# Keys permuted by transposes, prelude loads and statistics by need, two feature chunks in the key loop

### What is the reference?

```python
# features = layernorm(x)
txt_proj = textual_features @ Ws;  feat_proj = features @ W
h = tanh(txt_proj[:, None, :, :] + feat_proj[:, :, None, :] + b)      # (8, 512, 77, 512)
rho = einsum('bftd,d->bft', h, w[:, 0]) + (1.0 - qm)[:, None, :] * NEG
att = softmax(rho)
txt_h = att @ textual_features
x = x + tanh(txt_h @ Wcw.T + bcw) * features + tanh(txt_h @ Wcb.T + bcb)
# second half: h = layernorm(x); every row goes to its best expert, up to CAP = 640 rows each
x = x + scatter_gather(relu(h @ w1[e] + b1[e]) @ w2[e] + b2[e]) * top_prob
```

### What does the change do?

The permutation products become transposes against the permutation matrix. Ws is loaded ahead of x, five small loads move from ScalarE's queue to the sync queue behind the third batch of x, with a semaphore of their own. The statistics of x come in the groups 0, 1, 2, (3, 4), (5, 6, 7), the last inside batch 0 of the key loop. ScalarE reads the features of batches 0 and 1 out of PSUM, the second after batch 0's tanh. The transposition of batch 0's x moves into the middle of the key projection, the bias transposition behind the key loop, and the loop body projects two chunks instead of one.

```diff
+    INLOOP = 2
...
+            sp.dma_start(Ws_sb, Ws.rearrange("(c p) e -> p c e", p=P)).then_inc(s_Ws, 16)
             load_x(0)
             sp.dma_start(W_sb[:, :, :], W.rearrange("(c p) e -> p c e", p=P)).then_inc(s_ldW, 16)
-            sp.dma_start(Ws_sb, Ws.rearrange("(c p) e -> p c e", p=P)).then_inc(s_Ws, 16)
-            for n in range(1, B):
+            for n in range(1, 3):
+                load_x(n)
+            sp.dma_start(gw_rows[:, :], gate_w).then_inc(s_ldl, 16)
+            sp.dma_start(b1rows[:, :], b1.rearrange("e (f p) -> (e f) p", p=P)).then_inc(s_ldl, 16)
...
+            for n in range(3, B):
                 load_x(n)
...
@@ block.scalar
-            act.dma_start(gw_rows[:, :], gate_w).then_inc(s_ldw, 16)
-            act.dma_start(b1rows[:, :], b1.rearrange("e (f p) -> (e f) p", p=P)).then_inc(s_ldw, 16)
...
-            act.wait_ge(s_ldw, 9 * 16)
+            act.wait_ge(s_ldw, 4 * 16)
             for c in range(DC):
...
+                if c == DC // 2 - 1:
+                    x_highs(0)
             assert f == PRE_FILLS
             act.wait_ge(s_preF, PRE_FILLS)
-            x_highs(0)
+
+            def evac_f(n):
+
+                for c in range(DC):
+                    act.wait_ge(s_ffull, n * DC + c + 1)
+                    act.activation(featT[n % 2][:, c, :], bankA[c], ACT.Copy).then_inc(s_ffree, 1)
+
+            evac_f(0)
             act.wait_ge(s_Wsplit, 2)
             x_highs(1)
             act.wait_ge(s_lnx, 3)
             normalise(2)
-            normalise(3)
             act.wait_ge(s_ctl, 1)
-            act.wait_ge(s_lnx, B - 1)
...
             for bb in range(B):
                 keys(bb, n, k0)
...
+                if bb == 0:
+                    evac_f(1)
+                    act.wait_ge(s_ffree, 2 * DC)
+                    act.wait_ge(s_lnx, 4)
+                    normalise(3)
+                    act.wait_ge(s_ldl, 5 * 16)
...
@@ block.vector
             moments(pre, [0])
             normalise(0)
-            moments(pre, [1])
...
-            moments(pre, [2, 3])
             x_lows(0)
+            moments(pre, [1])
             normalise(1)
-            moments(pre, [4])
-
-            for c in range(DC):
-                evac_f(0, c)
+            moments(pre, [2])
...
-            moments(pre, [5])
             logit_evac(0)
+            x_lows(1)
             read_raw(0)
-            x_lows(1)
             logit_evac(1)
-            moments(pre, [6])
-            moments(pre, [7])
+            moments(pre, [3, 4])
             read_raw(1)
...
-            dve.wait_ge(s_blank, 16)
-            for c in range(DC):
-                evac_f(1, c)
+            dve.wait_ge(s_ldl, 5 * 16)
             x_parts(2)
...
+                if bb == 0:
+                    moments(ep, [5, 6, 7])
...
+            dve.wait_ge(s_b1, 1)
+            dve.tensor_copy(b1T[:, :], bankL[:, 0:E * NF])
             fin = Chain(s_fin, 0)
...
@@ block.tensor
                 for c in range(DC):
-                    ins = pe.matmul(bk[:, c * T:(c + 1) * T], ctx_sb[:, n, c * P:(c + 1) * P], perm[:, n, :],
-                                    start=True, stop=True)
+                    ins = pe.transpose(bk[:, c * T:(c + 1) * T], ctx_sb[:, n, c * P:(c + 1) * P], perm[:, n, :])
                 ins.then_inc(s_preA, 1)
...
+                if c2 == DC // 2 - 1:
+                    transposed(0)
             assert f == PRE_FILLS
-            transposed(0)
             pe.wait_ge(s_Wsplit, 2)
             project(0)
...
             logit_products(0)
+            transposed(1)
             raw_logits(0)
-            transposed(1)
             logit_products(1)
             project(1)
...
                     if bb + 2 < B:
                         pe.wait_ge(s_tfree, (bb + 3) * DC)
-                        project_chunk(0)
+                        for c2 in range(INLOOP):
+                            project_chunk(c2)
                     tokens_first(kk, g)
...
                 if bb + 2 < B:
-                    for c2 in range(1, DC):
+                    for c2 in range(INLOOP, DC):
                         ins = project_chunk(c2)
                     ins.then_inc(s_ffull, DC)
...
             expert_counts(B - 1)
+            pe.wait_ge(s_lrows, B)
+            pe.transpose(bankL[:, 0:E * NF], b1rows[:, :], ident[:, :]).then_inc(s_b1, 1)
```

More of the change, by code:

```diff
@@ L82, in xattn_moe_kernel @@
         gb_row = sb("gb_row", [P, E])
+        b1rows = sb("b1rows", [E * NF, P])
         mask_i = sb("mask_i", [T, B], i32)
@@ L138, in xattn_moe_kernel @@
         perm = part(prelude, "perm", [T, B, T])
+        ctxT = part(prelude, "ctxT", [P, DC, B, T])
+        gw_rows = part(prelude, "gw_rows", [E, D])
         gate_sel = part(prelude, "gate_sel", [P, 2, P])
         gate_rows = part(prelude, "gate_rows", [P, 2, HB_ * T])
-        ctxT = part(prelude, "ctxT", [P, DC, B, T])
-        b1rows = part(prelude, "b1rows", [E * NF, P])
-        gw_rows = part(prelude, "gw_rows", [E, D])
         blank = part(prelude, "blank", [P, PAY])
@@ L149, in xattn_moe_kernel @@
         rho_rows = part(attention, "rho_rows", [P, S])
+        featT1 = part(attention, "featT1", [P, DC, S])
         z = part(attention, "z", [P, NI, T])
         pw = part(attention, "pw", [P, 2, NI, T])
-        featT1 = part(attention, "featT1", [P, DC, S])
-        part(attention, "apart_from_prelude", [P, 3008])
+        part(attention, "apart_from_prelude", [P, 1496])
         logit_rows = part(attention, "logit_rows", [P, S])
@@ L204, in xattn_moe_kernel @@
         s_Ws = sem("key_projection_loaded")
-        s_ldw = sem("small_weights_loaded")
+        s_ldw = sem("key_side_columns_loaded")
+        s_ldl = sem("gate_rows_and_biases_loaded")
+        s_b1 = sem("b1_transposed")
         s_ldW = sem("W_loaded")
@@ L316, in _ @@
                 sp.dma_start(ctx_sb[:, some, :], ctx[some].rearrange("b t d -> t b d")).then_inc(s_ctx[hf], 16)
+            sp.dma_start(Ws_sb, Ws.rearrange("(c p) e -> p c e", p=P)).then_inc(s_Ws, 16)
             load_x(0)
             sp.dma_start(W_sb[:, :, :], W.rearrange("(c p) e -> p c e", p=P)).then_inc(s_ldW, 16)
-            sp.dma_start(Ws_sb, Ws.rearrange("(c p) e -> p c e", p=P)).then_inc(s_Ws, 16)
-            for n in range(1, B):
+            for n in range(1, 3):
+                load_x(n)
+            sp.dma_start(gw_rows[:, :], gate_w).then_inc(s_ldl, 16)
+            sp.dma_start(b1rows[:, :], b1.rearrange("e (f p) -> (e f) p", p=P)).then_inc(s_ldl, 16)
+            sp.dma_start(bc_col[:, 0:1], bcw.rearrange("(a o) -> a o", a=1).broadcast_to([P, 1])).then_inc(s_ldl, 16)
+            sp.dma_start(bc_col[:, 1:2], bcb.rearrange("(a o) -> a o", a=1).broadcast_to([P, 1])).then_inc(s_ldl, 16)
+            sp.dma_start(gb_row[:, :], gate_b.rearrange("(a o) -> a o", a=1).broadcast_to([P, E])).then_inc(s_ldl, 16)
+            for n in range(3, B):
                 load_x(n)
@@ L422, in _ @@
             pool.wait_ge(s_const, 17)
-            pool.wait_ge(s_ldw, 9 * 16)
+            pool.wait_ge(s_ldl, 5 * 16)
             pool.wait_ge(s_x[B - 1], 16)
@@ L496, in _ @@
                           allow_slow_non_contiguous=True).then_inc(s_ldw, 16)
-            act.dma_start(bc_col[:, 0:1], bcw.rearrange("(a o) -> a o", a=1).broadcast_to([P, 1])).then_inc(s_ldw, 16)
-            act.dma_start(bc_col[:, 1:2], bcb.rearrange("(a o) -> a o", a=1).broadcast_to([P, 1])).then_inc(s_ldw, 16)
-            act.dma_start(gb_row[:, :], gate_b.rearrange("(a o) -> a o", a=1).broadcast_to([P, E])).then_inc(s_ldw, 16)
             def x_highs(n):
@@ L555, in keys @@
             def keys(bb, n, k0):
-                act.wait_ge(s_ffree, DC * (bb + 1))
+                if bb > 1:
+                    act.wait_ge(s_ffree, DC * (bb + 1))
                 with act.Fori(0, n) as g:
@@ L580, in _ @@
             n, k0 = key_groups(0)
+            act.wait_ge(s_ffree, DC)
             for bb in range(B):
@@ L592, in _ @@
                     act.wait_ge(s_tfull, (bb + 3) * DC)
+                    act.wait_ge(s_lnx, 4 if bb == 0 else 5)
                     normalise(bb + 4)
@@ L814, in _ @@
                .then_inc(s_Wsplit, 1)
-            dve.wait_ge(s_ldw, 9 * 16)
+            dve.wait_ge(s_ldw, 4 * 16)
             pre.link(dve.tensor_reduce(gate_sel[:, :, 0], ident[:, :].rearrange("p (c q) -> p q c", c=DC)[:, 0:2, :],
@@ L851, in _ @@
                     dve.tensor_copy(z_half(which, hf), bankP[late % 2][:, 0:HB_ * T]).then_inc(s_lateF, 1)
-            dve.wait_ge(s_preA, PRE_FILLS + late + 1)
-            dve.tensor_copy(b1T[:, :], bankP[(late + 1) % 2][:, 0:E * NF]).then_inc(s_lateF, 1)
             def score_rows(bb):
@@ L962, in _ @@
                     read_counts(B - 2)
+                if bb == 0:
+                    moments(ep, [5, 6, 7])
                 if 1 <= bb < B - 2:
+                    if bb == 1:
+                        dve.wait_ge(s_blank, 16)
                     second_rows(ep, bb - 1)
```

(11 more changed lines are left out.)

### Where does the old version spend its time?

The page is one execution under the profiler, slowest core; times in us unless marked ns, Lnnn a source line. Parts: engine busy times, 40 slices in busy tenths (PEclk is TensorE's granted clock), DMA queues, the critical chain, the costliest instruction groups (busy, mean ns, idle before and its releaser), DMA issues.

```text
span 1215.5 us, 20227 instructions
## 1 busy us (share of the span) xinstructions
PE 1079.1 (89%) x5929; PEld 861.3 (71%) x5930; DVE 685.8 (56%) x1433; ACT 571.3 (47%) x915; POOL 111.9 (9%) x222
## 2 busy tenths in 40 slices
PE   6978898899857318999999999999999999999995
PEld 5755465565422117888889998889999999888894
DVE  6776164465272434557566445777445544576864
ACT  2227989878859413343342333444333233344541
POOL 0000001022041330001001000101000100010101
PEclk9999999999988659999999999999999999999998
DMA  9830000111022333325325222535222422253330
GB/s 304 301 135 1 0 35 1 70 70 70 0 88 86 131 123 124 102 71 186 103 69 184 69 69 69 199 111 173 83 87 69 164 69 69 77 192 133 130 122 23
DMA packets 79513, 126.51 MB, mean 104 GB/s; under 512 B 7766, under 2 KB 40662, under 8 KB 79474
## 3 DMA queue, kind: packets, MB, share of 16 engines
q1 hardware_dynamic: 68433, 99.92, 24.9%
q0 software_dynamic: 8336, 26.01, 5.8%
q10 hardware_dynamic: 2704, 0.10, 0.2%
HBM read 91.62 MB, written 37.90 MB: 107 GB/s over the span
## 4 chain that ended last, share of the span: by engine, by line
PE 57%; issue 3%; DVE 2%; DMA 1%; ACT 0%; POOL 0%; DVEq 0%; SPq 0%; ACTq 0%; POOLq 0%
PE PS L1325 29%; PE PS L1374 26%; PE PS L1313 1%; DMA xin<-dispatched 1%; DVE hh L1015 1%; DVE xl L1035 0%; ACT relu_out L625 0%; POOL out_dram L478 0%; DVE y_out L1058 0%; DVE y_out L1045 0%; DMA dispatched<-x_all,slot_idx 0%; DVE w2l L1006 0%; PE PS L1340 0%; POOL dispatched L467 0%; DVE hx L1029 0%
## 5 line engine op out<-in xcount | busy, mean ns | idle before, releaser
L625 ACT ACTIVATE relu_out<-PS,b1T 128x512 f32<-128x512 f32 (+1 forms) x256 | 137.4, 580 | 433.9 <-PE PS L1325 366.6
L561 ACT ACTIVATE h_ring<-featT,txtT 128x512 f32<-128x512 f32 x400 | 246.5, 708 | 37.4 <-PE PS L1251 26.3
L1325 PE MATMUL PS<-xh,w1h 128*128 (+2 forms) x704 | 234.9, 334 | 10.4 <-DVE xl L1035 5.2
L1325 PE MATMUL PS<-xh,w1l 128*128 (+2 forms) x704 | 234.1, 333 | 0.0
L1325 PE MATMUL PS<-xl,w1h 128*128 (+2 forms) x704 | 233.7, 332 | 0.0
L1015 DVE CAST hh<-relu_out 128x512 fp32r<-128x512 f32 x192 | 82.2, 428 | 252.2 <-ACT relu_out L625 252.2
L1374 PE MATMUL PS<-w2h,hh 128*128 128x512 f32 x506 | 203.1, 401 | 0.0
L1374 PE MATMUL PS<-w2l,hh 128*128 128x512 f32 x506 | 197.9, 391 | 0.0
L1374 PE MATMUL PS<-w2h,hl 128*128 128x512 f32 x506 | 197.6, 391 | 0.0
L1325 PEld LDWEIGHTS PS<-xh,w1h 128*128 128x128 f32 x704 | 133.5, 190 | 21.3 <-issue 14.0
L1325 PEld LDWEIGHTS PS<-xl,w1h 128*128 128x128 f32 x704 | 133.6, 190 | 6.7
(11 more groups left out here) (190 smaller groups left out, 1142.1 us busy)
## 6 DMA issues: line engine op xcount, KB each, us to landing
w1s<-in_L_ffn_w_dram SPq DMA_DIRECT2D x64, 512.0 KB, 4.4
w2s<-in_L_ffn_w_dram SPq DMA_DIRECT2D x64, 512.0 KB, 3.6
dispatched<-blank POOLq DMA_DIRECT2D x1, 10320.0 KB, 33.6
xin<-dispatched SPq DMA_DIRECT2D x7, 1290.0 KB, 7.8
x_all<-in_x_dram SPq DMA_DIRECT2D x8, 1024.0 KB, 15.9
out_dram<-x_all SPq DMA_DIRECT2D x8, 1024.0 KB, 4.8
b2wide<-in_L_ffn_b_dram SPq DMA_DIRECT2D x8, 256.0 KB, 8.2
xin<-dispatched SPq DMA_DIRECT2D x5, 258.0 KB, 5.0
```

What stands on the lines that cost most here:

```text
L561: ins = act.activation(h_ring[:, t, c, :], featT[bb % 2][:, c, :], ACT.Tanh, bias=txtT[:, c, bb, ds(g * G + t, 1)])
L625: ins = act.activation(relu_out[:, f, cols], src, ACT.Relu, bias=b1T[:, ds(j * QF + f, 1)])
L1325: ins = pe.matmul(dst, wt[k][:, c, f * P:(f + 1) * P], xt[:, ds(e % 2, 1), c, a:z].rearrange("p k n -> p (k n)"), start=(c == 0 and m == 0 ...
```

### How fast was the old version?

| what | value |
| --- | --- |
| median of three runs | 1220.44 us |
| the profiled execution | 1217.24 us, span 1215.5 us |
| TensorE busy | 1079.1 us (89%) |
| ScalarE busy | 571.3 us (47%) |
| VectorE busy | 685.8 us (56%) |
| L561 ScalarE tanh `h_ring` x400 | 246.5 us busy |
| L1251 TensorE `rho` x800 | 102.9 us busy, 27.3 us of idle before it, ended by the tanh |

### What happened to the run time?

New time over old: 1.0058, so slower.

The changed kernel takes 1226.89 us (median of five runs, 1225.99 to 1228.85) against 1220.44 us before: a ratio of 1.0058, 95% interval 1.0037 to 1.0080. It is slower by about 6.4 us, at the upper edge of the range given, and on the other side of the forecast. The profiled execution took 1228.74 us (span 1227.0 us).

The account below looks back on a forecast made before the run. The prediction took TensorE, nearly the limit beside ScalarE's tanh, to pace the loop with two chunks. From 1220.4 us, the prelude's -15 and the loop's +12 gave about 1218 us, range 1209 to 1227.

Parts of the forecast that it names:

- The prelude: Ahead of the key loop: batch 0's scores end some 22 us earlier, about 7 us return, net about -15 us.
- the statistics put in front of the reading of the features: On VectorE: three batches' statistics, about 11 us, precede reading batch 2's features; TensorE's next transposes wait, returning about 7 us.
- The permutation by transposes: In the prelude on TensorE: one-pass transposes replace two-pass key products, so the permutation falls from about 14 to 4 or 5 us.
- The loop's repeated matmuls: In the key loop: 19 chunks inside replace 6 behind it, 13 x 2.72 = 35.4 us more matmuls on TensorE.
- TensorE's waits for the tanh: In the key loop: swallow an estimated 2.15 us per group from the third, about 1.2 in the second, some 23 us.
- The step that failed: For the key loop: TensorE then paces it, and it becomes about 12 us longer.
- The sum: Whole kernel: 1220.4 - 15 for the prelude + 12 for the loop = about 1218 us.
- Moving the bias transpose behind the loop: Behind the key loop: the moved transpose is hidden under GpSimd's slot arithmetic.
- The other side named in the prediction: Small column loads or W land late; prelude gains only some 7 us against the loop's 12, about 1225 us; slower: 0.30.

### Why was the prediction wrong?

The main cause: the second feature chunk in the key loop costs more than all else in the change wins. With one chunk in the loop and everything else of the change kept, the kernel took 1196.84 us, 30.0 us less than the changed kernel's 1226.89 and about 23 less than the kernel before; the second chunk alone, put into the kernel before, made it 25.8 us slower (1245.22 against 1219.45 us).

- **The prelude: the mechanism right, the net of 15 us in part luck.** The prediction said that batch 0's scores would come some 22 us earlier and that the statistics put in front of the reading of the features would return about 7, for a net of 15. In the traces the score products of batch 0 (TensorE's reduction of the tanh) start 22.2 us earlier and those of batch 1 15.0 us earlier. But with one chunk in the loop batch 1 starts 18.0 us earlier: the statistics return 4 us, and the other 3 come from the second chunk, which lets VectorE start on them later. The permutation by transposes took 5.24 us, where 4 or 5 were forecast.
- **The loop's repeated matmuls: the mechanism right, the size somewhat large.** The prediction counted 13 extra chunks of 2.72 us, 35.4 us, and let TensorE's waits for the tanh swallow 23 us of them, leaving 12. The waits in the kernel before were 22.5 us from batch 1 to batch 6, and they vanished. In the groups of batches 1 to 5, up to the first chunk of each batch's last group, the changed kernel takes 149.8 us where it was 139.9: 9.9 us, of which 1.4 are one stretch of score products at a lower granted clock. A settled group became 0.21 us longer, 10.01 instead of 9.80.
- **The step that failed** is the one that took this as all that the loop loses, "it becomes about 12 us longer". Batches 1 to 5 became 26.5 us longer in the traces, and 16.7 of them lie at the ends of the batches, which the sum had at nothing. For the loop the prediction followed TensorE and ScalarE and left VectorE out. The second chunk stands ahead of the transposition of the group's scores instead of behind it. So in the last group of a batch the scores reach VectorE 2.7 us later, and VectorE has about 9.05 us of its own chain from there to the reading of the next features, for which TensorE's transposes wait. Behind the scores' transposition TensorE has one chunk less to do in those 9 us, and before the change its transposes had come only 0.96 us behind that reading. Four waits, 9.6 us in all, a longer wait at the end of batch 5 (4.7 us instead of 2.0), and slower transposes and logits came of it. With the second chunk put behind the scores' transposition, the same matmuls took 8.6 us less (1218.26 us), and the wait at the end of batch 1 was gone; waits of 1.4 us stayed in batches 2 to 4, since VectorE's chain also waits for expert counts that TensorE issues behind the loop.
- **The sum.** Forecast -15 + 12 = -3 us, or 1217.4 us, which the prediction rounds to 1218. Measured: the change without the second chunk -22.6 us, the second chunk alone +25.8 us, and 3.1 us by which both together lengthen batch 0 in the traces; that makes +6.3 us, where the medians say +6.4 (the parts are known to about 1 us, so that a fit this close is chance). Moving the bias transpose behind the loop, which the prediction took as hidden, shows no cost: from batch 6 on the two traces keep their distance.
- **The other side named in the prediction**, late small loads or a late W that shorten the prelude's gain, did not happen: TensorE waited 0.87 us for the columns and ScalarE 1.10 us for W. A time near its 1225 us came about for another reason: the loss came from the loop, for which no way to lose more was named.

Behind the 2.5 us wait of batch 1 the granted clock fell from 1.00 to 0.50, the 1.2 GHz level, though TensorE was busy again through the next 4 us with transposes and small products. Behind the waits of 2.3 us at the ends of batches 2 and 3, also followed by transposes, it stayed at 1.00, so that a wait of this length did not always cost it; no run here shows what decides.

### What carries over to other kernels?

Work that is put into a run-time loop's body is repeated in every turn; count the turns first, and then set the extra work against the waits that the body really has. When work is moved ahead of a product for which another engine starts a chain, follow that chain to where it comes back: here one chunk of 2.7 us, moved from behind that product to ahead of it, turned a hidden chain of 9 us into a new or longer wait at the end of batch after batch. An edit of several parts is worth one run with each suspicious part undone; here one constant separated about -23 us from +6 us.

### What did the runs show of the hardware that was not expected?

The transposes against a permutation matrix leave one record in the trace for each of the 32 blocks, where the fp32 product left two: the permutation of eight batches went from about 14 us (64 records) to 5.24 us (32 records), with ScalarE's copies (0.94 us for two batches) between them. Waits of 2.3 to 2.5 us on TensorE were followed by a granted clock of 0.50 to 0.58 at the ends of batches 1 and 4 and by 1.00 at the ends of batches 2 and 3 of the same run.
